# State inputs projected inside the h2 product, and routed rows scattered back tile by tile

### Which function is being tuned?

```python
xn = layernorm(x)
h = silu(causal_conv(xn @ in_w.T + in_b))
xp = h @ xp_w.T + xp_b                      # the states' inputs: 32 columns
a, b = exp(-exp(xp[:16])), silu(xp[16:]) * h.sum(-1)
state = scan(state * a + b)                 # 16 states, along the sequence
g = gelu(gelu((silu(xn @ w1) * (xn @ w2)) @ h1) @ h2)
x = x + state @ out_w.T + out_b + g @ w3
xn = layernorm(x)
# test-time training attention: 16 heads, chunks of 64 tokens; each chunk's gradient
# step changes the weights that the next chunk uses
x1 = ttt(xn) @ wo
# experts: 8, each token goes to its best two
share = top2(sigmoid(xn @ gate_w.T + gate_b)) / sum
routed = sum over the two of share * (gelu(xn @ mw1[e] + b1[e]) @ mw2[e] + mb2[e])
x = x + x1 + routed + 0.1 * shared_expert(xn)
```

### Which lines change?

In the first layer the two matmuls of the states' inputs move from behind the h2 product to between its second and third round of four. ScalarE's work on their result moves ahead of its h2 activations, and VectorE's gating and scan move ahead of the diagonals of the second norm. In the second layer each scattered row gets two more columns, the row of DRAM to which its result is to return and its share. GpSimd reads the two columns out of each group of four loaded tiles into small arrays; ScalarE multiplies by the share as it takes an expert tile's result out of PSUM, and GpSimd scatters each tile's 128 rows to their return rows, a section or more after the tile. Four plain loads then bring the rows in token order; the stores of tiles, the 32 gathers and the 32 scalings are gone. The expert steps are laid out anew over the sections, and the powers for the third section's queries come behind the scatters in every block.

```diff
+ROW = D + 2
...
+        xg = sb("xg", [P, 2, 4, ROW])
...
+        slot_row = sb("slot_row", [P, QUADS * 4], U32)
+        slot_share = sb("slot_share", [P, QUADS * 4])
+        row_of = sb("row_of", [P, QUADS * 4])
+        place_no = sb("place_no", [P, QUADS * 4])
+        row_no = sb("row_no", [P, NT])
...
+        ys_dram = nc.dram_tensor("ys_dram", (SLOTS + 2 * TOK, D), F32, kind="Internal").ap()
...
-        STEPS = {(0, 3): 5, (1, 0): 4, (1, 1): 1, (1, 2): 6, (1, 3): 5,
-                 (2, 0): 4, (2, 1): 1, (2, 2): 7, (2, 3): 5, (3, 0): 3}
+        STEPS = {(0, 3): 6, (1, 0): 5, (1, 1): 1, (1, 2): 5, (1, 3): 4,
+                 (2, 0): 5, (2, 1): 1, (2, 2): 5, (2, 3): 4, (3, 0): 5}
...
+        tags_at, scatters_at = {}, {}
+        for n in range(QUADS):
+            tags_at.setdefault(max((0, 3), section_after(4 * n - 6)), []).append(n)
+        for k in range(TILES):
+            scatters_at.setdefault(section_after(k + 2), []).append(k)
...
                 if n >= 2:
                     sp.wait_ge(r_act, taken_no["qt", n - 2, 0])
+                    sp.wait_ge(b_tag, 3 * (n - 1))
...
-                if k % 4 == 3 or k == TILES - 1:
-                    sp.wait_ge(r_act, taken_no["y", k, 0])
-                    sp.dma_start(ys_dram[n * 4 * P:(n + 1) * 4 * P].rearrange("(t p) d -> p t d", p=P),
-                                 ybuf[:, n % 2]).then_inc(y_st[n % 2], 16)
-                    if n in (3, 7):
-                        comb_of(1 if n == 3 else 2)
+                if k in (15, 31):
+                    comb_of(1 if k == 15 else 2)
             comb_of(3)
+            sp.wait_ge(s_add, NBLK)
+            for m in range(8):
+                sp.wait_ge(y_sc[m], 16 * len(range(m, TILES, 8)))
+            for b in range(NBLK):
+                sp.dma_start(got[:, b].rearrange("p (j s) d -> p j s d", s=2),
+                             ys_dram[SLOTS + 2 * NB * b:SLOTS + 2 * NB * (b + 1)].rearrange("(j p s) d -> p j s d", p=P, s=2))\
+                    .then_inc(g_ld[b], 16)
...
+            moved = [0]
+
+            def tagged(ins):
+                ins.then_inc(x_tag, 1)
+
+            def rows_out(count):
                 for _ in range(count):
-                    s, j = divmod(moved["out"], NT)
-                    moved["out"] += 1
-                    if s == 0 and j == 0:
-                        pool.wait_ge(z_st, 16)
-                        pool.wait_ge(b_pos, 1)
-                        pool.wait_ge(r_act, taken_no["x", 0, 3])
+                    s, j = divmod(moved[0], NT)
+                    moved[0] += 1
+                    if j == 0:
+                        if s:
+                            pool.wait_ge(x_sc, NT * 16)
+                            tagged(pool.tensor_scalar(xtok[:, :, D:D + 1], row_of[:, 0:NT].unsqueeze(2), 1.0, None, ALU.add))
+                        else:
+                            pool.wait_ge(z_st, 16)
+                            pool.wait_ge(b_pos, 1)
+                            pool.wait_ge(r_act, taken_no["x", 0, 3])
+                            tagged(pool.tensor_tensor(xtok[:, :, D:D + 1], row_no[:, :].unsqueeze(2),
+                                                      posf[:, 0:NT].unsqueeze(2), ALU.subtract))
+                            tagged(pool.tensor_tensor(row_of[:, 0:NT], row_no[:, :], posf[:, NT:2 * NT],
+                                                      ALU.subtract))
+                        tagged(pool.tensor_copy(xtok[:, :, D + 1:ROW], share[:, s * NT:(s + 1) * NT].unsqueeze(2)))
+                        pool.wait_ge(x_tag, 5 if s else 3)
                     pool.indirect_dma_start(xs_dram, bass.IndirectOffsetOnAxis(
                         ap=pos[:, s * NT + j:s * NT + j + 1], axis=0), xtok[:, j, :], None).then_inc(x_sc, 16)
 
-            def gather_rows(count):
-                for _ in range(count):
-                    b, k = divmod(moved["in"], 8)
-                    moved["in"] += 1
-                    at = (k % 2) * NT + b * 4 + k // 2
-                    if k == 0 and b == 0:
-                        pool.wait_ge(s_add, NBLK)
-                        for n in range(2):
-                            pool.wait_ge(y_st[n], QUADS // 2 * 16)
-                    pool.indirect_dma_start(got[:, b, k, :], None, ys_dram, bass.IndirectOffsetOnAxis(
-                        ap=pos[:, at:at + 1], axis=0)).then_inc(g_ld[b], 16)
+            def slot_tags(n):
+                pool.wait_ge(xg_ld[n % 2], 16 * (n // 2 + 1))
+                pool.tensor_tensor(row_of[:, 4 * n:4 * n + 4], xg[:, n % 2, :, D], place_no[:, 4 * n:4 * n + 4],
+                                   ALU.add).then_inc(b_tag, 1)
+                pool.wait_ge(b_tag, 3 * n + 1)
+                pool.tensor_copy(slot_row[:, 4 * n:4 * n + 4], row_of[:, 4 * n:4 * n + 4]).then_inc(b_tag, 1)
+                pool.tensor_copy(slot_share[:, 4 * n:4 * n + 4], xg[:, n % 2, :, D + 1]).then_inc(b_tag, 1)
+
+            def rows_back(k):
+                pool.wait_ge(b_tag, 3 * (k // 4 + 1))
+                pool.wait_ge(r_act, taken_no["y", k, 0])
+                pool.indirect_dma_start(ys_dram, bass.IndirectOffsetOnAxis(ap=slot_row[:, k:k + 1], axis=0),
+                                        ybuf[:, k // 4 % 2, k % 4], None).then_inc(y_sc[k % 8], 16)
 
             def rows(i, c):
                 if i == 0:
-                    scatter_rows((12, 12, 8, 0)[c])
-                if i == NBLK - 1:
-                    gather_rows((0, 14, 14, 4)[c])
+                    rows_out((12, 12, 8, 0)[c])
+                for n in tags_at.get((i, c), ()):
+                    slot_tags(n)
+                for k in scatters_at.get((i, c), ()):
+                    rows_back(k)
...
-                    if c == NCH - 1 and i + 1 < NBLK:
-                        query_deviations(i, c - 1)
                     rows(i, c)
-                    if c == NCH - 1 and i + 1 == NBLK:
+                    if c == NCH - 1:
                         query_deviations(i, c - 1)
                     if c == NCH - 2 and i + 1 < NBLK:
...
+            def state_inputs(i):
+                pe.wait_ge(a_hs.sem, a_hs.at(i, DC))
+                to = open_slot("xp", i, 0)[0:96]
+                for k in range(DC):
+                    mm = pe.matmul(to, xp_w[:, k], hs[:, k], start=(k == 0), stop=(k == DC - 1))
+                mm.then_inc(a_xp.sem, 1)
...
+                    if k == 1:
+                        state_inputs(i)
...
-                pe.wait_ge(a_hs.sem, a_hs.at(i, DC))
-                to = open_slot("xp", i, 0)[0:96]
-                for k in range(DC):
-                    mm = pe.matmul(to, xp_w[:, k], hs[:, k], start=(k == 0), stop=(k == DC - 1))
-                mm.then_inc(a_xp.sem, 1)
...
-                pe.wait_ge(g_sc, b + 1)
+                pe.wait_ge(g_ld[b], 16)
...
-                if len(ahead_of) == 2:
-                    squared(*ahead_of[1])
-                if i == NBLK - 1:
-                    gates_in(1, 0, NT - NCH)
-                for m in range(KC):
-                    act.wait_ge(a_h2.sem, a_h2.at(i, m + 1))
-                    act.activation(g2[:, m], slot_bank("h2", i, m), ACT.Gelu,
-                                   scale=col("h2_s", m)).then_inc(a_g2.sem, 1)
-
                 act.wait_ge(a_xp.sem, a_xp.at(i, 1))
...
                 if len(ahead_of) == 2:
+                    squared(*ahead_of[1])
+                if i == NBLK - 1:
+                    gates_in(1, 0, NT - NCH)
+                for m in range(KC):
+                    act.wait_ge(a_h2.sem, a_h2.at(i, m + 1))
+                    act.activation(g2[:, m], slot_bank("h2", i, m), ACT.Gelu,
+                                   scale=col("h2_s", m)).then_inc(a_g2.sem, 1)
+
...
-                if n >= 2 and t == 0:
-                    act.wait_ge(y_st[n % 2], n // 2 * 16)
-                act.activation(ybuf[:, n % 2, t], take("y", k, 0)[:, 0:P], ACT.Copy).then_inc(r_act, 1)
+                if t == 0:
+                    act.wait_ge(b_tag, 3 * (n + 1))
+                if k >= 8:
+                    act.wait_ge(y_sc[k % 8], k // 8 * 16)
+                act.activation(ybuf[:, n % 2, t], take("y", k, 0)[:, 0:P], ACT.Identity,
+                               scale=slot_share[:, k:k + 1]).then_inc(r_act, 1)
...
-            def rows_scaled(b):
-                act.wait_ge(g_ld[b], 8 * 16)
-                for k in range(8):
-                    at = (k % 2) * NT + b * 4 + k // 2
-                    ins = act.activation(got[:, b, k], got[:, b, k], ACT.Identity, scale=share[:, at:at + 1])
-                ins.then_inc(g_sc, 1)
...
+                    act.wait_ge(x_tag, 3)
...
-                if len(ahead_of) == 2:
-                    deviations(*ahead_of[1])
-                    diagonals(*ahead_of[1])
...
+                if len(ahead_of) == 2:
+                    deviations(*ahead_of[1])
+                    diagonals(*ahead_of[1])
+                if i == NBLK - 1:
```

(56 more changed lines are left out.)

### What does the profiler show before the change?

How to read it: one execution, slowest core, us unless ns; L and a number is a source line. 1 busy time by engine, 2 the same in 40 slices (tenths; PEclk the granted TensorE clock), 3 DMA queues, 4 the chain that set the end, 5 groups by cost and what they waited for, 6 DMA issues and landing times.

```text
span 713.2 us, 13480 instructions
## 1 busy us (share of the span) xinstructions
PE 634.8 (89%) x5423; PEld 417.6 (59%) x5423; DVE 423.6 (59%) x775; ACT 307.3 (43%) x613; POOL 255.7 (36%) x193
## 2 busy tenths in 40 slices
PE   3998999899899899789889999999999997956786
PEld 1443644344245364455567878788779876644665
DVE  0442160361351319686886978888868868829294
ACT  1443234534234455144255555575357653314051
POOL 1090000002200006786951213811325621848661
PEclk9998699999699899899899999999999999966589
DMA  7940000000000000110261412544207400110101
GB/s 271 304 135 8 7 1 0 15 1 0 15 1 0 10 6 20 32 34 16 91 216 61 150 45 84 172 119 130 68 29 217 137 22 17 26 28 19 50 16 45
DMA packets 40349, 46.66 MB, mean 65 GB/s; under 512 B 9672, under 2 KB 25696, under 8 KB 39904
## 3 DMA queue, kind: packets, MB, share of 16 engines
q1 hardware_dynamic: 38240, 41.61, 18.8%
q0 software_dynamic: 2048, 4.20, 2.0%
HBM read 36.29 MB, written 9.50 MB: 64 GB/s over the span
## 4 chain that ended last, share of the span: by engine, by line
PE 70%; DVE 12%; issue 5%; POOL 5%; ACT 4%; another core or an unknown queue 2%; DMA 2%; POOLq 0%; SPq 0%; ACTq 0%; DVEq 0%
PE ps L838 9%; PE ps L775 8%; PE ps L787 8%; PE ps L941 7%; PE ps L949 4%; PE ps L904 4%; PE ps L912 4%; PE ps L991 3%; PE ps L864 3%; PE ps L1007 3%; PE ps L764 2%; PE ps L761 2%; PE ps L765 2%; POOL xs_dram L638 2%
## 5 line engine op out<-in xcount | busy, mean ns | idle before, releaser
L625 POOL TENSOR_TENSOR small<-small 128x8 f32<-128x8 f32 x32 | 52.5, 1655 | 139.9 <-DVE small L1604 139.2
L583 POOL TENSOR_TENSOR small<-small 128x4 f32<-128x4 f32 x8 | 8.8, 1098 | 223.7 <-DVE small L1424 223.7
L941 PEld LDWEIGHTS ps<-wst,work 64*64 64x64 f32 x1792 | 56.0, 145 | 30.4 <-DVE wst L1638 13.7
L941 PE MATMUL ps<-wst,work 64*64 64x64 f32 x1792 | 61.0, 233 | 12.6 <-remote 3.8
L669 POOL TENSOR_TENSOR small<-small 128x8 f32<-128x8 f32 x32 | 52.1, 1647 | 41.6 <-DVE small L1596 41.6
L775 PE MATMUL ps<-work,l 128*128 128x512 f32 x128 | 56.6, 595 | 0.0
L787 PE MATMUL ps<-work,l 128*128 128x512 f32 x128 | 56.2, 593 | 0.0
L1294 ACT ACTIVATE work<-ps,b1t 128x128 f32<-128x128 f32 x156 | 44.5, 368 | 22.6 <-PE ps L904 22.6
L1262 ACT ACTIVATE sq<-ps 128x512 f32<-128x512 f32 x32 | 19.1, 597 | 73.2 <-PE ps L941 73.2
L638 POOL DMA_INDIRECT xs_dram<-wtile,pos x32 | 46.1, 1440 | 9.8 <-issue 9.8
L991 PE MATMUL ps<-l 64*64 64x64 f32 x1024 | 34.3, 233 | 14.6 <-ACT x_sb L1332 7.6
(11 more groups left out here) (223 smaller groups left out, 1396.4 us busy)
## 6 DMA issues: line engine op xcount, KB each, us to landing
wtile<-in_mw SPq DMA_DIRECT2D x48, 256.0 KB, 3.2
got<-in_mw SPq DMA_DIRECT2D x30, 256.0 KB, 3.1
xs_dram<-ybuf SPq DMA_DIRECT2D x1, 2560.0 KB, 13.0
xg<-xs_dram SPq DMA_DIRECT2D x10, 256.0 KB, 3.5
ys_dram<-ybuf SPq DMA_DIRECT2D x10, 256.0 KB, 3.7
l<-in_h SPq DMA_DIRECT2D x2, 1024.0 KB, 7.5
x_sb<-in_xT SPq DMA_DIRECT2D x4, 256.0 KB, 4.8
x_dram<-x_sb SPq DMA_DIRECT2D x4, 256.0 KB, 2.4
```

The lines of the kernel that those rows point to most:

```text
L625: pool.tensor_tensor(small[:, 240 + 8 * p:248 + 8 * p], small[:, 224 + 8 * p:232 + 8 * p], small[:, 384:392], ALU.pow).then_inc(q_r.sem, 1)
L941: mm = pe.matmul(ps[64 * b:64 * b + 64, at:at + HD], x[r, q, fr:fr + CH], w(r, b, q), start=False, stop=True, skip_group_check=True)
```

### How fast was the old version?

| what | value |
|---|---|
| time, median of 3 runs | 716.07 us (714.84 to 718.2) |
| the profiled execution | 715.07 us, span 713.2 us |
| TensorE matmuls | 634.8 us, 89% of the span |
| VectorE | 423.6 us, 59% |
| ScalarE | 307.3 us, 43% |
| GpSimd | 255.7 us, 36% |
| mean granted clock of TensorE | 0.925 of full speed |
| chain of work that ended last | TensorE 70%, VectorE 12%, GpSimd 5%, ScalarE 4% |

### What was predicted before the run?

TensorE's chain bounds the first layer's four blocks but no longer the second layer's last block. 716 - 11 (first layer) - 15 (last block) - 2 (expert steps) + 9 (added work) = 697 us, 684 to 709 in 8 of 10 cases.

### Did it help?

The edit saved 4.8% of the run time.

The changed kernel takes 682.84 us (median of 10 runs, 674.93 to 696.71) beside 714.11 us for the kernel before (10 runs, 711.22 to 718.2). The ratio is 0.9518, 95% interval 0.9479 to 0.9557, or 34 us less (0.0482 x 714.11); the two medians lie 31 us apart. The changed kernel's executions spread more widely than those of before.

What follows compares the result with a forecast made beforehand.

Steps and rivals of the forecast that it cites:

- the first layer at 11 us: First layer's four blocks: state inputs inside the h2 product remove about 11 us of TensorE's 12.4 us wait for the scan.
- The last block at 15 us: Second layer's last block: without gathers, scalings and TensorE's 6.9 us wait, 103 us become about 88, so 15 less.
- The price of the scatters: Second layer: 39 scatters and thirty small tag operations on GpSimd cost 4 us in the first block, 5 in full ones.
- the expert steps moved out of full blocks: Full blocks 1 and 2: moving three expert steps net out of them gives about 2 us, at 1.5 us each.
- the rows' gain: Second layer: 15 us less in the last block, 2 less for moved expert steps, 9 more for added work.
- The rival: Ten full sections: scatters hold GpSimd's powers and instruction fetching 3 us each, making about 730 us; slower 0.06.
- the tail's low clock: Last block, in the rival: the granted clock, 0.78 and 0.65 in two sections, stays low, leaving 5 us of gain there.

Runs made afterwards that it cites:

- two other runs with its first layer: The changed kernel with the first layer's order as before, ratio 0.9873; and the kernel before with plain loads in place of the gathers, ratio 0.9714.

### Why the forecast of 697 us was too high

**The main cause.** The kernel got 34 us faster because the first layer lost a wait of TensorE together with the low clock behind it (23 us, measured with that part of the change alone at ratio 0.9679), and because the indirect gathers went out of the last three sections (20 us, measured with only the gathers replaced by plain loads, ratio 0.9714; 15 of its 19 us between the profiled spans lie there); the scatters that replaced them and what else came with the rows took about 11 us back, so that the rows' part alone gave 9 us (ratio 0.9873). The two parts together give 0.9679 x 0.9873 = 0.956, near the 0.952 of the whole; by the medians they give 22 and 2 us of the whole's 31, so the rows' share is the uncertain one.

**The step that failed: the first layer at 11 us.** The forecast took the 12.4 us that TensorE waited for the scan in four blocks, less 1 us, as all that moving the state inputs into the h2 product could give, and so put the clock behind the wait at nothing, without a reason. The move gave 23 us. The row of the waits counts only idle time; what a wait does to the work behind it stands in the granted clock. In block 0 the products of folded weights behind the wait took 10.3 us at a granted clock of 0.50, after a stretch of 8.7 us with 5.42 us of matmuls. With four unread matmuls put into the wait of each block, which in block 0 ended at the same time as before (67.2 us), the same products took 5.4 us (68.26 to 73.64 us) where they had taken 10.3 (69.14 to 79.40), and the whole kernel took 11 us less (704.38 us, ratio 0.9849). So the clock is worth 11 us and the wait 12, and they add up: the second layer's first gradient rates come at 275.1 us in the kernel before (272.4 in two other runs with its first layer), at 262.0 with the waits filled, and at 249.9 with the state inputs moved, and the granted clock up to there is 0.92, 0.98 and 0.97. The Trainium skill ("TensorE: Matmul & The Clock Gate", Part 1) says that TensorE's clock is gated between 1.2 and 2.4 GHz by how busy the engine has been; the runs agree, with 0.50 behind the wait and 1.00 in the 8.7 us from 60.5 to 69.2 us once it was filled.

**The last block at 15 us: right cause, too small.** The forecast had 103 us of three sections become 88. They took 81.9 us in the profiled execution of the whole change, 22 less than the 103.6 of before, and 84.9 with the routed rows' part alone. Its grounds were GpSimd's gathers, ScalarE's scalings and a wait of 6.9 us for these. The runs put most of it on the gathers: with plain loads and all scalings kept, the three sections took 88.3 us. No run parts the 6.4 us between 88.3 and 81.9. What the two long bursts of gathers cost was not GpSimd's own time, for its next power behind them still waited 7.3 and 3.2 us for VectorE. The traces put it with ScalarE and TensorE, which stood beside the gathers with no releaser in the program: 12.8 us in all on ScalarE in the first two of these sections, and none with plain loads. With the gathers gone the rows also arrive earlier and the granted clock in these two sections is higher (0.98 and 0.85 for 0.79 and 0.65); how the 20 us divide among these was not tried.

**The price of the scatters: right sign, 11 us in the place of 7.** The forecast put 9 us on the added work, 4 of them on the first block and 5 on the full ones, and 2 us back for the expert steps moved out of full blocks. With the rows' part alone (the changed kernel with the first layer's order as before) the first block's four sections took 0.8 us more than before, and the nine behind them 10.8 us more (234.3 for 223.5). By its time this kernel stands 11 us above what plain loads alone gave (0.9873 and 0.9714 of 713 us), and 18 by the medians (711.25 and 693.38). Replacing the 39 scatters by plain stores in the whole change gave 6.5 us by the ratios (0.9518 less 0.9427, of 714) and 9 by the medians; the nine sections then took 226.5 us. It also took gaps away that the scatters bring: at one place in the first section of the last block TensorE's 64 matmuls came in one run of 1.91 us, where with the rows' part alone they had come as 50, 5, 5 and 4, and ScalarE's idle time ahead of its work on them fell from 2.50 to 0.44 us. The rest is with the tag columns, the wait between the two halves of the first scatters and the moved steps; no run parts these. That the rows' gain was forecast at 8 us and measured at 9 by the ratio is luck: in the rows' part alone the last three sections gave 18.7 us for the 15 forecast, and the sections ahead of them took 11.6 us for the 7.

**The rival did not come.** The strongest case for slower was 3 us in each of ten full sections for scatters that hold up GpSimd's powers. The rows' part alone lengthened the thirteen sections ahead of the last three by 11.6 us in all, 6.2 of them in one (the first of block 1), which also had an expert step more and in which 1.5 us of idle time was followed by a stretch at a granted clock of 0.66. And the tail's low clock didn't keep the gain away: the second of the last three sections had 0.72, and took 23.4 us for 33.3.

**What stays open.** Why ScalarE and TensorE stop beside indirect transfers. The profile names no releaser. The Trainium skill ("Runtime: NRT & Kernel Launch", Instruction fetch mechanics) says that each engine fetches its instructions over a DMA queue of its own, and that the cost is mostly hidden. A fetch held up behind the rows of a gather or scatter is one possible cause, and the profile has queues of the kind "instruction" with 43 and 18 packets, but no run here shows it: in the trace of the kernel before none of the 43 begins within the first long burst of gathers, and the one in the second took 0.96 us, as long as most (median 1.00). Nor was it tried which part of the scatters makes the changed kernel's times spread; with plain stores four executions lay within 3 us.

### What carries over to other kernels?

Price a wait of TensorE by the granted clock of the stretch behind it as well as by its idle time; a few unread matmuls in the wait tell the two apart, provided they are sized by a matmul's time from start to start. Look for idle time without a releaser on engines that have nothing to do with an indirect transfer, in the stretch where it is issued: this is a cost that GpSimd's own rows don't show. Here 39 scatters in groups of at most five cost 6.5 us more than plain stores, and 32 gathers, 28 of them in two long groups, 20 us more than plain loads; whether the size of the groups or the stage in which they run makes the difference was not tried.

### What did the runs show of the hardware that was not expected?

Useless work made the kernel faster: sixteen matmuls whose results nobody reads took 11 us off, since the clock fell less behind the waits (in block 0 a granted clock of 1.00 in the stretch that holds the wait, and 0.83 in the 10.3 us behind, where it had been 0.89 and 0.50). A burst of indirect transfers has its price in other engines: beside 28 gathers in two sections ScalarE lost 12.8 us. In the kernel before, the sixth transfer of each of its five bursts of 8 to 14 took GpSimd 4.9 to 5.0 us, where most others took 0.95. In the changed kernel eight scatters that follow four others after a pause of 6.7 us have none that long, and of the 39 new scatters, in groups of at most five, two took 5.0 us.
